# Two fused transformer blocks with experts: ScalarE issues the experts' weights loads in place of the sync engine

### What does this kernel compute?

```python
# block 0: one head, then an FP4-quantised SwiGLU (128 -> 352 -> 128)
h = layernorm(x) * (1 + ca) + sa;  x = x + ga * attn0(h)
h = layernorm(x) * (1 + cb) + sb;  x = x + gb * fp4_ffn(h)
# block 1: causal attention with 16 heads of 8, then experts (128 -> 704 -> 128)
h = layernorm(x) * (1 + ca) + sa;  x = x + ga * attn1(h)
h = layernorm(x) * (1 + cb) + sb
logits = h @ gate_w.T                       # experts 4 to 7 are masked out
top_w, top_idx = top_k(softmax(logits), 2)  # cw: the two weights, normalised
y = einsum(silu(h @ w1[e]) * (h @ w3[e]), w2[e])   # for every expert e
x = x + gb * sum_e cw[:, e] * y[:, e]
```

### Which lines change?

The expert numbers of a group are read by ScalarE, and it issues the group's twelve weights loads. The sync engine keeps the four row numbers, the blocks and all other transfers. A new signal, `experts_read`, tells GpSimd that ScalarE has read the table too. ScalarE's order is told from another point of the cycle (its last six parts of a turn were the first ones before, one pair nearer), and the numbers of `USES`, which count the freeing of PSUM banks, follow from that. Apart from the new parts the order of ScalarE's work is the same.

```diff
 def sp_order(do):
-    do(0, "read"), do(0, "blocks", 0), do(0, "weights", 0), do(0, "weights", 1), do(0, "weights", 2), do(0, "blocks", 1)
-    do(0, "weights", 3), do(0, "weights", 4), do(2, "store_q"), do(2, "store_k"), do(1, "turn_att"), do(0, "weights", 5)
-    do(0, "blocks", 2), do(2, "stack"), do(0, "weights", 6), do(1, "store3"), do(2, "load3"), do(0, "weights", 7)
-    do(0, "blocks", 3), do(0, "weights", 8), do(2, "load4"), do(0, "weights", 9), do(2, "stack_v"), do(0, "weights", 10)
-    do(0, "weights", 11), do(2, "stack_max"), do(4, "load2"), do(5, "load1")
+    do(0, "read"), do(0, "blocks", 0), do(0, "blocks", 1), do(2, "store_q"), do(2, "store_k"), do(1, "turn_att")
+    do(0, "blocks", 2), do(2, "stack"), do(1, "store3"), do(2, "load3"), do(0, "blocks", 3), do(2, "load4")
+    do(2, "stack_v"), do(2, "stack_max"), do(4, "load2"), do(5, "load1")
 def act_order(do):
-    do(3, "norm3"), do(0, "gate", 10), do(3, "turn3"), do(2, "rows", 0), do(2, "rows", 1), do(2, "rows", 2)
-    do(0, "gate", 11), do(4, "norm2"), do(2, "weigh", 0), do(1, "lift", 0), do(2, "rows", 3), do(2, "weigh", 1)
-    do(2, "rows", 4), do(2, "rows", 5), do(3, "query1"), do(4, "turn2"), do(3, "key1"), do(4, "gate0", 0)
-    do(4, "gate0", 1), do(2, "weigh", 2), do(2, "weigh", 3), do(4, "gate0", 2), do(2, "turn_att"), do(1, "gate", 0)
-    do(1, "gate", 1), do(4, "gate0", 3), do(1, "gate", 2), do(5, "norm1"), do(1, "lift", 1), do(5, "turn1")
...
+    do(1, "read"), do(1, "weights", 0), do(1, "weights", 1), do(2, "weigh", 0), do(1, "lift", 0), do(2, "rows", 3)
+    do(1, "weights", 2), do(2, "weigh", 1), do(2, "rows", 4), do(2, "rows", 5), do(1, "weights", 3), do(3, "query1")
+    do(4, "turn2"), do(3, "key1"), do(4, "gate0", 0), do(4, "gate0", 1), do(2, "weigh", 2), do(2, "weigh", 3)
+    do(4, "gate0", 2), do(2, "turn_att"), do(1, "gate", 0), do(1, "weights", 4), do(1, "gate", 1), do(1, "weights", 5)
+    do(4, "gate0", 3), do(1, "gate", 2), do(5, "norm1"), do(1, "lift", 1), do(5, "turn1"), do(1, "gate", 3)
+    do(1, "weights", 6), do(3, "value1"), do(1, "weights", 7), do(5, "key0"), do(1, "gate", 4), do(2, "norm4")
+    do(1, "gate", 5), do(1, "weights", 8), do(5, "query0"), do(2, "turn4"), do(1, "lift", 2), do(1, "weights", 9)
+    do(2, "logits"), do(5, "scores0", 0), do(4, "turn_h", 0), do(1, "gate", 6), do(4, "turn_h", 1), do(1, "weights", 10)
+    do(4, "turn_h", 2), do(3, "carry"), do(2, "ranks_out"), do(4, "turn_h", 3), do(3, "turn_max"), do(1, "weights", 11)
     do(5, "scores0", 1), do(1, "gate", 7), do(1, "gate", 8), do(1, "lift", 3), do(5, "probs0", 0), do(5, "probs0", 1)
-    do(1, "gate", 9)
+    do(1, "gate", 9), do(4, "norm3"), do(1, "gate", 10), do(4, "turn3"), do(3, "rows", 0), do(3, "rows", 1)
+    do(3, "rows", 2), do(1, "gate", 11), do(5, "norm2")
 # sync engine, read:
-                for b in range(BLOCKS):
-                    picks["expert", b] = sp.value_load(table[0:1, BLOCKS + b:BLOCKS + b + 1], min_val=0, max_val=EXP - 1)
 # GpSimd, make_table:
                     pool.wait_ge(table_read.sem, table_read.at(it.earlier(), 1))
+                    pool.wait_ge(experts_read.sem, experts_read.at(it.earlier(), 1))
 # ScalarE:
+            def read(it):
+                act.wait_ge(table_ready.sem, table_ready.at(it, 1))
+                act.sem_inc(s_past_act, 1)
+                for b in range(BLOCKS):
+                    experts[b] = act.value_load(table[0:1, BLOCKS + b:BLOCKS + b + 1], min_val=0, max_val=EXP - 1)
+                act.sem_inc(experts_read.sem, 1)
+                experts_read.sent += 1
+            def weights(it, u):
...
+                if old:
+                    act.wait_ge(down_done.sem, down_done.at(old, k + 1))
+                    act.sem_inc(s_past_act, 1)
+                src = w_all[bass.ds(experts[u // UNITS] * UNITS + u % UNITS, 1)].rearrange("o p c -> (o p) c")
+                send(act.dma_start(wring[:, u % RING, :], src), w_loaded[u % RING])
```

More of the change, by code:

```diff
@@ L137, in act_order @@
 def act_order(do):
-    do(3, "norm3"), do(0, "gate", 10), do(3, "turn3"), do(2, "rows", 0), do(2, "rows", 1), do(2, "rows", 2)
-    do(0, "gate", 11), do(4, "norm2"), do(2, "weigh", 0), do(1, "lift", 0), do(2, "rows", 3), do(2, "weigh", 1)
-    do(2, "rows", 4), do(2, "rows", 5), do(3, "query1"), do(4, "turn2"), do(3, "key1"), do(4, "gate0", 0)
-    do(4, "gate0", 1), do(2, "weigh", 2), do(2, "weigh", 3), do(4, "gate0", 2), do(2, "turn_att"), do(1, "gate", 0)
-    do(1, "gate", 1), do(4, "gate0", 3), do(1, "gate", 2), do(5, "norm1"), do(1, "lift", 1), do(5, "turn1")
-    do(1, "gate", 3), do(3, "value1"), do(5, "key0"), do(1, "gate", 4), do(2, "norm4"), do(1, "gate", 5), do(5, "query0")
-    do(2, "turn4"), do(1, "lift", 2), do(2, "logits"), do(5, "scores0", 0), do(4, "turn_h", 0), do(1, "gate", 6)
-    do(4, "turn_h", 1), do(4, "turn_h", 2), do(3, "carry"), do(2, "ranks_out"), do(4, "turn_h", 3), do(3, "turn_max")
+    do(1, "read"), do(1, "weights", 0), do(1, "weights", 1), do(2, "weigh", 0), do(1, "lift", 0), do(2, "rows", 3)
[7 more added lines that the diff above has]
+    do(4, "turn_h", 2), do(3, "carry"), do(2, "ranks_out"), do(4, "turn_h", 3), do(3, "turn_max"), do(1, "weights", 11)
     do(5, "scores0", 1), do(1, "gate", 7), do(1, "gate", 8), do(1, "lift", 3), do(5, "probs0", 0), do(5, "probs0", 1)
-    do(1, "gate", 9)
+    do(1, "gate", 9), do(4, "norm3"), do(1, "gate", 10), do(4, "turn3"), do(3, "rows", 0), do(3, "rows", 1)
+    do(3, "rows", 2), do(1, "gate", 11), do(5, "norm2")
 def dve_order(do):
@@ L476, in adaln_two_blocks @@
         s_pads, s_padt, s_done = sem("s_pads_stored"), sem("s_pad_tile"), sem("s_outputs_stored")
-        s_past, s_past_sp = sem("s_pool_waited"), sem("s_sync_waited")
+        s_past, s_past_sp, s_past_act = sem("s_pool_waited"), sem("s_sync_waited"), sem("s_scalar_waited")
         s_flush, s_flushed = sem("s_flush_places"), sem("s_flush_stored")
@@ L516, in adaln_two_blocks @@
         step4 = signal("step4", 19)
-        table_ready, table_read, step5 = signal("table_ready", 1), signal("table_read", 1), signal("step5", 24)
+        table_ready, table_read, experts_read, step5 = signal("table_ready", 1), signal("table_read", 1), signal("experts_read", 1), signal("step5", 24)
         blk_loaded = [signal(f"blk_loaded{b}", 1, 16) for b in range(BLOCKS)]
@@ L693, in blocks @@
                 send(sp.dma_start(blk[:, b], src), blk_loaded[b])
[L695 to L706, removed]
             def store(src, dst, n):
@@ L750, in turn_att @@
                     send(sp.dma_start(att_nat[:, t, :], att_rows[16 * t:16 * (t + 1), :, :]), rows_back)
-            turns(sp, sp_order, dict(load1=load1, load2=load2, load3=load3, load4=load4, store3=store3, read=read, blocks=blocks, weights=weights, store_q=store_q, store_k=store_k, stack=stack, stack_v=stack_v,
+            turns(sp, sp_order, dict(load1=load1, load2=load2, load3=load3, load4=load4, store3=store3, read=read, blocks=blocks, store_q=store_q, store_k=store_k, stack=stack, stack_v=stack_v,
                            stack_max=stack_max, turn_att=turn_att))
@@ L1182, in gate @@
                     send(a(tt[:, u % 2, :], ps.bank(f"eg{u}")[:], ACT.Tanh, scale=0.5), tanh_ready)
+            experts = {}
+            def read(it):
[6 more added lines that the diff above has]
+            def weights(it, u):
+                if first_pair(it) and u == 0:
+                    for e in range(EXP):
+                        act.wait_ge(s_wall[e], 16)
+                    act.wait_ge(s_wd, 16 * 5 * EXP)
+                old, k = previous(it, u, RING, STEPS)
+                if old:
[3 more added lines that the diff above has]
+                send(act.dma_start(wring[:, u % RING, :], src), w_loaded[u % RING])
             def normalise(it, n, k, src, dst, rstd, done):
@@ L1219, in _ @@
                             turn_max=turn_max, rows=rows, weigh=weigh, turn_att=turn_att, turn4=turn4, logits=logits,
-                            ranks_out=ranks_out, lift=lift, gate=gate), {("turn1",): first_away, ("scores0", 1): fp4_gate, ("probs0", 1): fp4_up, ("turn2",): fp4_down_,
+                            ranks_out=ranks_out, lift=lift, gate=gate, read=read, weights=weights), {("turn1",): first_away, ("scores0", 1): fp4_gate, ("probs0", 1): fp4_up, ("turn2",): fp4_down_,
                             ("norm2",): later_uppers, ("norm3",): later_away})
@@ L1870, in _ @@
                            gate=gate, up=up, down=down), {("scores0", 1): lambda: fp4_turn(0), ("out0",): lambda: fp4_turn(1), ("turn2",): lambda: fp4_turn(2)})
-        moe = [table_ready, table_read, step5, *blk_loaded, *w_loaded, xs_ready, tanh_ready, down_done, y_ready, added]
+        moe = [table_ready, table_read, experts_read, step5, *blk_loaded, *w_loaded, xs_ready, tanh_ready, down_done, y_ready, added]
         moe += [s for table in (ps.ready, ps.freed) for key, s in table.items() if key[-1]]
```

### What does the profiler show before the change?

How to read it: one execution, slowest core, us unless ns; L and a number is a source line. 1 busy time by engine, 2 the same in 40 slices (tenths; PEclk the granted TensorE clock), 3 DMA queues, 4 the chain that set the end, 5 groups by cost and what they waited for, 6 DMA issues and landing times. The chain is left out here.

```text
span 1657.5 us, 38101 instructions
## 1 busy us (share of the span) xinstructions
PE 1390.6 (84%) x11601; PEld 1111.6 (67%) x11601; DVE 1165.7 (70%) x2655; ACT 840.2 (51%) x1690; POOL 780.7 (47%) x1324
## 2 busy tenths in 40 slices
PE   2456778789999999999999999999999889884776
PEld 1333555557777777777777777777878777674776
DVE  5567777869797979787878787888887864531222
ACT  1333636364747474746566565656565646341111
POOL 1000142525555564646464647373737374656443
PEclk9777878869999999999999999999999999897898
DMA  6223132346666666665757474848384848563765
GB/s 214 86 93 110 44 106 80 111 151 201 186 198 188 188 197 191 189 205 175 222 168 229 162 235 140 257 119 275 114 263 125 239 142 253 157 213 112 209 209 159
DMA packets 205053, 286.62 MB, mean 173 GB/s; under 512 B 36544, under 2 KB 167872, under 8 KB 200800
## 3 DMA queue, kind: packets, MB, share of 16 engines
q1 hardware_dynamic: 172048, 246.82, 46.1%
q0 software_dynamic: 25824, 27.35, 7.6%
q10 hardware_dynamic: 7088, 11.29, 1.9%
HBM read 211.06 MB, written 66.72 MB: 168 GB/s over the span
## 5 line engine op out<-in xcount | busy, mean ns | idle before, releaser
L944 POOL DMA_INDIRECT out_x<-ys,blk x134 | 237.9, 1776 | 305.9 <-issue 130.2
L1822 PE MATMUL bank<-xs_hi,wring 128*128 128x256 f32 x804 | 260.0, 323 | 9.6 <-DMA wring<-w_all 4.2
L1458 DVE TENSOR_REDUCE mneg<-bank 128x2 f32<-128x512 f32 (+1 forms) x384 | 236.2, 680 | 8.2 <-PE bank L1705 7.1
L1839 PE MATMUL y_ps<-wring,h 128*128 128x128 f32 (+1 forms) x1608 | 234.0, 288 | 0.1
L1823 PE MATMUL bank<-xs_hi,wring 128*128 128x256 f32 x804 | 229.1, 285 | 0.0
L1824 PE MATMUL bank<-xs_lo,wring 128*128 128x256 f32 x804 | 228.4, 284 | 0.0
L1839 PEld LDWEIGHTS y_ps<-wring,h 128*128 128x128 f32 (+1 forms) x1608 | 206.3, 196 | 21.4 <-issue 12.3
L1527 DVE TENSOR_TENSOR h<-tt,bank 128x512 f32<-128x512 f32 x168 | 114.6, 684 | 150.4 <-PE bank L1824 124.9
L1131 ACT ACTIVATE arena<-bank 128x512 f32<-128x512 f32 x384 | 197.6, 608 | 21.9 <-PE bank L1753 14.5
L1822 PEld LDWEIGHTS bank<-xs_hi,wring 128*128 128x128 f32 x804 | 155.4, 193 | 23.8 <-issue 11.8
L1823 PEld LDWEIGHTS bank<-xs_hi,wring 128*128 128x128 f32 x804 | 155.7, 194 | 5.6 <-issue 3.1
(11 more groups left out here) (258 smaller groups left out, 3034.1 us busy)
## 6 DMA issues: line engine op xcount, KB each, us to landing
wring<-w_all SPq DMA_DIRECT2D x201, 640.0 KB, 7.2
blk<-queue SPq DMA_DIRECT2D x67, 272.0 KB, 4.0
q_stack<-q_rows SPq DMA_DIRECT2D x16, 1024.0 KB, 7.2
k_stack<-k_rows SPq DMA_DIRECT2D x16, 1024.0 KB, 9.6
rows<-mod_rows SPq DMA_DIRECT2D x32, 384.0 KB, 4.2
q_rows<-qk_halves SPq DMA_DIRECT2D x48, 256.0 KB, 6.7
k_rows<-qk_halves SPq DMA_DIRECT2D x48, 256.0 KB, 5.4
w_all<-wring ACTq DMA_DIRECT2D x4, 1536.0 KB, 6.8
```

The lines of the kernel that those rows point to most:

```text
L944: send(g.indirect_dma_start(acc, bass.IndirectOffsetOnAxis(ap=blk[:, b, t, IDCOL:IDCOL + 1].bitcast(I32), axis=0), ys[:, b % 2, t, :], Non ...
L1458: frees(v.tensor_reduce(dst, ps.bank(use)[:].rearrange("p (h k) -> p h k", k=P if name[0] == "A" else S), AX, ALU.max, negate=True), use)
L1822: mm(dst[:, at], w_hi[:, w], xs_hi[:, b % 2, :], start=True, stop=False)
L1839: last = mm(y_ps[:, at:at + P], h32[rows_, u % 3, SLOTS * c + P * t:SLOTS * c + P * (t + 1)], wd[rows_, n, P * c:P * (c + 1)], start=j == ...
```

### How fast was the old version?

| | |
|---|---|
| median of 3 runs | 1663.05 us (1658.97 to 1668.71) |
| the profiled execution | 1659.26 us, span 1657.5 us |
| TensorE busy | 1390.6 us, 84% |
| VectorE busy | 1165.7 us, 70% |
| ScalarE busy | 840.2 us, 51% |
| GpSimd busy | 780.7 us, 47% |
| weights loads | 201, of 640 KB, 7.2 us from issue to landing |
| block loads | 67, of 272 KB, 4.0 us from issue to landing |
| seven turns of 77 us from 650 us | TensorE 72.61 us busy in each, ScalarE 45.60 us |

### What was predicted before the run?

TensorE sets the pace in the steady loop, with ScalarE's softmax stretch as tight around a group's start. 16 groups at 1.8 us make 29 us, less 8 us for the last three: +21 us, 1683 us, range 1652 to 1706.

### What happened to the run time?

Run time went up by 3.2%.

The changed kernel takes 1714.76 us (median of 4 runs, 1712.87 to 1717.59) against 1661.01 us for the kernel before in the same session: a ratio of 1.0318, 95% interval 1.0287 to 1.0350. It is slower by 3.2%, above the range forecast (1652 to 1706 us). The profiled execution has a span of 1713.7 us, 56.2 us longer than that of before.

The account below looks back on a forecast made before the run.

Parts of the forecast that it names:

- Block 0 leaves 2.5 us sooner: Start of a group, sync queue: four of eight register loads go, so block 0 is issued about 2.5 us sooner.
- TensorE's wait for it, 1.6 us a turn, vanishes: Start of a group: TensorE's wait for block 0, read as 14.3 us in nine turns, should vanish.
- The loads cost 0.6 us each and the issues 0.68 us: ScalarE's softmax stretch: 3.8 us ahead of the first weighted-sum copy, 5.1 us ahead of the token tile's copy.
- 1.65 us of it is free: ScalarE's idle time before the block copy absorbs 1.65 us of the added loads and issues.
- The way in which I said that the time could end faster: ScalarE's loads and issues run during its former activation, block 0's gain counts fully: about 1637 us; chance of faster 0.2.
- Up to 3 us of new wait a turn: TensorE's product with the next pair's token tile: 5.1 - 1.65 - 0.5 leaves up to 3 us of new wait.
- net 1.4 us: Each turn on TensorE: up to 3 us of new wait against 1.6 us saved on block 0.
- 1.8 us with the first normalisation: Each turn: 0.4 us added for two issues ahead of the first normalisation; over 16 groups 29 us.
- The last three groups get back about 2.5 us each, 8 us: End of the kernel, where groups have little but the experts to do: about 2.5 us saved each, 8 us.

### Why was the prediction right in direction and too small?

The main cause. ScalarE works its list in order, and four register loads of the experts now stand in it ahead of copies and exponentials that TensorE waits for. With three of these loads moved some 13 us later in the turn and one weights issue some 6 us, out of that stretch, and nothing left out, the kernel went from 1693.1 to 1655.0 us, 0.4% faster than the kernel before; both of these had the loop's jump back at its former place. In the changed kernel as it is, ScalarE makes no arithmetic for 5.1 to 5.6 us a loop turn there, TensorE waits 5.5 to 6.05 us, and a loop turn takes 92.0 us and not 85.4 us. Two things make the loads so dear: the loop's jump back, which the change puts right ahead of them, is worth half of the 6.6 us, and within the whole the work behind the wait runs at half the clock, 2.4 us.

- **Block 0 leaves 2.5 us sooner, and TensorE's wait for it, 1.6 us a turn, vanishes.** Right in mechanism. It is issued 3.1 us after the table is written and not 5.2 us, 2.0 us sooner, and the wait fell from 14.3 to 2.4 us in 700 us. The 1.6 us was a misreading: 14.3 us were divided by nine turns, as if a turn took 77 us. A turn takes 85.4 us (the stretches of 77 us in the table of the profile before are not turns), and the row has seven waits, 2.0 us each. With no loads on ScalarE at all and the sources of the weights fixed, the rest of the change is a gain: 84.1 us a turn, 1641.6 us.
- **The loads cost 0.6 us each and the issues 0.68 us, and 1.65 us of it is free.** The sum was well sized. With the jump back at its former place, four loads and two issues took 3.8 us from the start of the normalisation to the copy and left a gap of 2.2 us, 3.8 us less 1.65 us. That the 1.65 us fits is luck: it was taken from ScalarE's idle time ahead of the block copy, and what hid part of the loads was the normalisation, which happens to take 1.65 us too. The way in which I said that the time could end faster, loads and issues running under an activation already begun, was thus true of both, but one activation of 1.65 us does not cover 3.8 us. Without the loads the two issues fit under it, and the gap was 0.09 us.
- **Up to 3 us of new wait a turn against 1.6 us saved, net 1.4 us, 1.8 us with the first normalisation.** This step failed: a loop turn grew by 6.6 us. With the jump back at its former place its waits were right: TensorE waited 2.8 us anew and 1.7 us less for block 0, net 1.1 us. Yet that turn grew by 3.3 us, and in the changed kernel by another 3.3 us. Two terms were missing, both put at nothing without a reason.
- **The missing jump.** I took ScalarE's order to be the same but for the new parts, and did not ask where its loop jumps back. The change puts the jump right ahead of the loads. With the jump alone put back, the time is 1693.1 us and not 1714.8 us, a loop turn is 88.7 us, the first load starts 0.15 us and not 2.9 us after the normalisation begins, and the gap is 2.2 us and not 5.1 us. With the jump moved alone, in the kernel before, there is no difference (1664.3 us, ratio 1.0004, interval 0.9982 to 1.0027), so it is the two together. In the changed kernel the instruction queue q14 fetches 46 pieces between 500 and 1300 us, with the jump put back 6: five more a turn, of which four lie around the jump in the turn looked at. The Trainium skill, page "Runtime: NRT & Kernel Launch", section "Instruction fetch mechanics", states that a taken branch whose target is outside the small window of instructions held by the engine has to wait for a transfer. The trace agrees with that in the four pieces around the jump; why the same rule leaves the jump free in the other kernels of this case, with 6 to 9 pieces in the same stretch, is not shown here.
- **The missing clock.** TensorE's granted clock stays at 1.00 in all nine loop turns of the kernel before, in which TensorE waits for block 0 up to 2.2 us at a time. In the changed kernel it falls to 0.50 during the wait of 5.5 to 6.05 us and stays there for 6.8 to 10.2 us, of which up to 3.1 us are still the wait. With that wait filled by products with zeros the clock stayed at 1.00 and the same work took 7.8 us and not 10.3 us: 2.5 us a turn. With the jump back at its former place it was 10.0 us against 7.85 us before, 2.1 us a turn. The prediction counted waits only. The Trainium skill, page "TensorE: Matmul & The Clock Gate", Part 1, states that the clock is set by how busy TensorE has recently been; the trace agrees, with 0.50 after the wait and 1.00 when it was filled.
- **The last three groups get back about 2.5 us each, 8 us.** Right in size: from the last ranks copy to the end it is 163.3 us and not 170.8 us, 7.5 us less. How much each of the three groups got back was not read.

The sum of a loop turn, as TensorE sees it: in the mean of the changed kernel's turns 5.7 us more between the transpose of block 0 and the work behind the wait, 2.4 us more for that work at the lower clock, 1.7 us less waiting for block 0, in all 6.4 us of the 6.6 us. With the jump at its former place it is 2.8 + 2.1 - 1.7 = 3.2 us of 3.3 us. Left open is why this placement of the jump goes with fetches of instructions and others do not, whether by the length of the loop or by where it starts; it was not tried.

### What carries over to other kernels?

When work that "only issues transfers" moves to an engine that computes, ask what arithmetic already handed over it can run under: two issues fitted under a normalisation of 1.65 us, while four register loads and two issues, 3.8 us, held up the next copy by 2.2 us. With three of the loads 13 us later a turn was within 1.0 us of one without any loads (85.1 against 84.1 us). A new order of an engine's loop also has a new place for its jump back; look for it, and for instruction fetches in the loop. A wait of TensorE that grows from 2 to 5 us is not to be priced by its length alone: look at what the granted clock does behind it.

### What did the runs show that I had not expected?

- A load of a register from SBUF takes 0.28 us and its register arithmetic 0.15 us on ScalarE's sequencer, and with the jump at its former place the next begins some 0.5 us after the last (four from 1058.5 to 1060.1), while the activations already handed over go on. It is not always so short: where three of the loads stood later in the turn, one took 0.82 us. The Trainium skill, page "DMA: Bandwidth & Descriptors", section "Latency and other measured facts", gives a floor of about 600 ns for such a load; these rows have it at about 0.5 us from one to the next, and the measurement decides.
- With the jump at its former place TensorE waits 2.8 us a turn, and the clock fell as well, for 6.8 us in each loop turn, while the block wait of up to 2.2 us at nearly the same place in the kernel before left it at 1.00. The length of the wait does not decide alone: in the kernel with only the jump moved, waits of up to 2.25 us left the clock at 1.00 in eight loop turns and were followed by 6.8 us at 0.50 in the ninth. There the transposes and the work behind them took 9.7 us and not 7.85 us, and the turn 88.1 us and not 85.5 us.
- The weights landed sooner from ScalarE's queue than from the sync engine's, 5.0 us after issue in place of 7.2 us (medians). It was worth nothing in the loop: between 700 and 1400 us no wait of TensorE is put down to a transfer of weights in either kernel.
